# Router of a two-layer attention and expert kernel: who normalizes the last rows, and the order of searches, logits and row additions

## The edit

Four moves, with no change to what is computed. The fourth group's rows are normalized by ScalarE, behind its high parts of the third group, and no longer by VectorE. VectorE makes the third group's low parts ahead of the first search, and the fourth group's ahead of the second. TensorE runs the logits of the third and fourth groups in a row, and does one more chunk of the shared up product before it sums the ids. Two additions of finished rows to the residual move from behind `place()` into it.

```diff
--- before.py
+++ after.py
@@ -1852,6 +1852,7 @@
             high_x(1)
             logits_copy(0)
             high_x(2)
+            normed_x(3)
             logits_copy(1)
             high_x(3)
             logits_copy(2)
@@ -1877,13 +1878,6 @@
 
         @block.vector
         def _(dve):
-            def normed_x(g):
-                dve.wait_ge(router.rstd_ready, g + 1)
-                for i in range(GT):
-                    dve.wait_ge(turned, (g - 2) * GT + i + 1)
-                    dve.wait_ge(row_stored[g % 2][i], 16)
-                    router.row_on_vector(dve, kept.x, g * GT + i, xn[g % 2][:, i, :])
-
             def low_x(g):
                 for i in range(GT):
                     dve.wait_ge(hi_ready, g * GT + i + 1)
@@ -1969,11 +1963,13 @@
                 part = wide[:, 0:2 * NT, :].rearrange("p (c j) e -> p c j e", c=2)
                 on(dve.tensor_tensor(part, picked[:, :, :, :], along(base[:, :, :], 2, 1), ALU.mult))
                 on(dve.tensor_reduce(rank[:, :, :], part, AX_X, ALU.add))
+                add_rows(0, (0,))
                 on(dve.tensor_tensor(part, picked[:, :, :, :], along(along(slot_start[:, :], NT, 1), 2, 1), ALU.mult))
                 on(dve.tensor_reduce(first[:, :, :], part, AX_X, ALU.add))
 
                 on(dve.tensor_tensor(part, along(rank[:, :, :], NT, 3), along(along(tile_ends[:, 1:NT + 1], NT, 1), 2, 1),
                                      ALU.is_ge))
+                add_rows(0, (1,))
                 on(dve.tensor_reduce(skip[:, :, :], part, AX_X, ALU.add))
                 step.tick(dve.scalar_tensor_tensor(lane[:, :, :], skip[:, :, :], float(-P), rank[:, :, :], ALU.mult, ALU.add))
                 on(dve.tensor_tensor(first[:, :, :], first[:, :, :], skip[:, :, :], ALU.add))
@@ -2039,12 +2035,11 @@
             router.stats_on_vector(dve, kept.x, range(NT - 2, NT))
             router.means_on_vector(dve, NG - 1)
             low_x(1)
-            normed_x(3)
+            low_x(2)
             dve.wait_ge(set_pool, 2)
             members(0, best(0))
-            low_x(2)
+            low_x(3)
             members(1, best(1))
-            low_x(3)
             members(2, best(2))
             members(3, best(3))
             split_hidden(0, (0, 1))
@@ -2053,7 +2048,6 @@
             plan_tiles()
             split_hidden(0, (3,))
             place()
-            add_rows(0, (0, 1))
             dve.wait_ge(split.lo_ready, len(split.parts))
             number_lanes()
             add_rows(0, (2,))
@@ -2220,17 +2214,17 @@
             x_turns(3)
             turn_logits(1)
             logits_part(2)
+            logits_part(3)
             turn_logits(2)
-            logits_part(3)
             turn_logits(3)
             pe.wait_ge(logits_ready, NG)
             up_part(0, (0,))
             count_members()
             up_part(0, (1, 2, 3))
             down_part(0)
-            up_part(1, (0,))
+            up_part(1, (0, 1))
             sum_ids()
-            up_part(1, (1, 2, 3))
+            up_part(1, (2, 3))
             down_part(1, (0,))
 
             pe.wait_ge(planned, 1)
```

## The computation

```python
xt = x.reshape(B * S, H)                       # normalized rows, 2048 x 512
sh_mid = gelu(einsum('th,ehd->ted', xt, Wsh_up))
shared_out = einsum('ted,edh->th', sh_mid, Wsh_down)
probs = softmax(xt @ W_router, axis=-1)        # 16 experts
top_v, top_i = top_k(probs, 2)
gate = sum(one_hot(top_i, 16) * top_v[..., None], axis=1)
rt_mid = gelu(einsum('th,ehd->ted', xt, Wrt_up))
routed_out = einsum('ted,edh->th', rt_mid * gate[:, :, None], Wrt_down)
return x + shared_out + routed_out
```

## Baseline

| what | value |
|---|---|
| median of three executions | 1091.59 us |
| profiled execution: time, span | 1092.58 us, 1090.8 us |
| TensorE busy in the span | 921.0 us, 84% |
| VectorE, ScalarE, GpSimd busy | 732.7, 479.1, 387.8 us |
| granted TensorE clock, whole span | 0.944 |
| granted clock, 774.0 to 787.5 us | 1.00 |
| granted clock, 787.5 to 803.4 us | 0.79 |
| granted clock, 803.4 to 848.8 us | 1.00 |
| row fetches by index: issue to landing, min, median, max | 3.2, 3.6, 6.5 us |

### One profiled run, no edit

One profiled execution on the slowest core, in us unless ns is written; L12 is line 12 of the kernel. 1 busy time (PEld: TensorE's weight loads), 2 busy tenths in 40 slices (PEclk: granted clock), 3 DMA queues, 4 the chain that ended last, 5 costly groups with the idle time before them and its releaser, 6 DMA issues. The chain is left out here.

```text
span 1090.8 us, 15045 instructions
## 1 busy us (share of the span) xinstructions
PE 921.0 (84%) x4445; PEld 725.8 (67%) x4447; DVE 732.7 (67%) x1241; ACT 479.1 (44%) x847; POOL 387.8 (36%) x332
## 2 busy tenths in 40 slices
PE   1148768889999999997598789789899999999998
PEld 1137556667877778775377667567677777777676
DVE  5978988647777777775654177589857455545466
ACT  3424443248888788886233455354531000000121
POOL 4522110017877878776300000031600222222174
PEclk9968888899999999999599899979999999999999
DMA  6210100031222212220200021120402576764377
GB/s 215 85 39 0 39 1 0 1 112 54 107 75 84 106 53 106 79 80 21 86 1 0 29 78 39 34 85 1 154 29 101 190 250 226 243 243 131 108 233 230
DMA packets 37255, 102.16 MB, mean 94 GB/s; under 512 B 5136, under 2 KB 6160, under 8 KB 34640
## 3 DMA queue, kind: packets, MB, share of 16 engines
q1 hardware_dynamic: 22832, 66.76, 17.5%
q0 software_dynamic: 6320, 20.71, 6.5%
q10 hardware_dynamic: 8064, 14.21, 3.6%
HBM read 80.82 MB, written 20.84 MB: 93 GB/s over the span
## 5 line engine op out<-in xcount | busy, mean ns | idle before, releaser
L764 POOL TENSOR_TENSOR expert_hid<-expert_prod,expert_gates 128x512 f32<-128x512 f32 x128 | 212.8, 1668 | 65.8 <-DVE expert_prod L842 64.3
L842 DVE TENSOR_TENSOR expert_prod<-up,expert_relu 128x512 f32<-128x512 f32 x128 | 88.0, 688 | 72.7 <-ACT expert_relu L802 72.7
L1787 POOL DMA_INDIRECT route_rows<-xn_scratch,slot_token x47 | 44.7, 952 | 187.1 <-PE turn L2176 136.5
L797 ACT ACTIVATE expert_relu<-gate 128x512 f32<-128x512 f32 x128 | 76.5, 598 | 49.0 <-PE gate L61 48.3
L833 DVE TENSOR_TENSOR expert_hidp_lo<-expert_hid,expert_hidp_hi 128x512 fp32r<-128x512 f32 x128 | 96.1, 751 | 0.1
L1839 ACT ACTIVATE route_rows<-up 128x256 f32<-128x256 f32 x47 | 18.0, 384 | 169.9 <-PE up L2189 169.9
L2199 PE MATMUL row<-w_ring,route_rows 128*128 x188 | 88.3, 593 | 0.0
L790 ACT ACTIVATE expert_hidp_hi<-expert_hid 128x512 fp32r<-128x512 f32 x128 | 80.2, 626 | 3.9 <-POOL expert_hid L764 1.9
L802 ACT ACTIVATE expert_relu<-expert_relu 128x512 f32<-128x512 f32 x128 | 79.7, 623 | 0.1
L2025 DVE COPY route_rows<-row 128x512 f32<-128x512 f32 x47 | 32.5, 691 | 42.8 <-PE row L2199 42.8
L59 PE MATMUL gate<-latent_p_hi,expert_w_hi 128*128 128x512 f32 x128 | 52.3, 408 | 9.6 <-DVE expert_prod L842 6.5
(11 more groups left out here) (373 smaller groups left out, 2472.2 us busy)
## 6 DMA issues: line engine op xcount, KB each, us to landing
expert_gates<-gate_scratch SPq DMA_DIRECT2D x16, 1024.0 KB, 5.3
y_scratch<-route_rows ACTq DMA_DIRECT2D x47, 256.0 KB, 3.0
w_ring<-in_wrt_up SPq DMA_DIRECT2D x16, 512.0 KB, 3.9
w_ring<-in_wrt_down SPq DMA_DIRECT2D x16, 512.0 KB, 5.6
expert_raw<-in_experts SPq DMA_DIRECT2D x16, 384.0 KB, 3.0
x_rows<-in_x SPq DMA_DIRECT2D x4, 1024.0 KB, 5.4
ctx_t<-in_ctx_t SPq DMA_DIRECT2D x4, 1024.0 KB, 5.1
ctx_raw<-in_ctx_t SPq DMA_DIRECT2D x4, 1024.0 KB, 4.9
```

What stands on the lines that cost most here:

```text
L764: pool.tensor_tensor(hid[:, m % 4], prod[:, m % 2], gates[:, i, g * GW:(g + 1) * GW], ALU.mult).then_inc(hid_ready, 1)
L797: act.activation(relu[:, m % 2], gate_bank[m % 2][:, :], ACT.Relu).then_inc(relu_done, 1)
L842: dve.tensor_tensor(prod[:, m % 2], up_bank[m % 2][:, :], relu2[:, m % 2], ALU.mult).then_inc(prod_ready, 1)
L1787: pool.indirect_dma_start(rows[:, s % 2, :], None, kept.xn_dram, bass.IndirectOffsetOnAxis(slot_token[:, s:s + 1], 0)).then_inc(fetched[s ...
```

## Timing with the edit

The kernel now needs 0.88% less time.

The kernel after takes 1081.0 us, the median of five runs (1080.43 to 1082.38), beside 1091.59 us for the one before (1088.26 to 1093.04, five runs). The ratio is 0.9912, with a 95% interval of 0.9889 to 0.9935: 7 to 12 us less.

The account below looks back on a forecast made before the run. It took TensorE, working in program order into a TensorE-bound slot loop, as the bound. 1091.6 - 5.8 - 2.6 gave 1083.2 us; it predicted 1083.4 us, range 1080.0 to 1087.0.

Parts of the forecast that it names:

- First stretch: Fourth group's turns up to the first shared product: that product starts at 797.6 instead of 803.36 us, 5.8 us gained.
- the clock: After TensorE's idle, turns ran at 1.94 us per eight against 1.06 earlier; they should end by 788.8 instead of 793.9.
- rows handed to ScalarE: ScalarE, idle 2.69 us, takes the fourth group's rows at 0.73 us each; third group's low parts then end near 785.1.
- Logits of two groups in a row: On TensorE, ahead of the first shared product: 2.9 us for each group, to 794.8 us; no separate gain given.
- Second stretch: First shared product to first slot's turn: idle of 1.61 and 1.01 us filled, TensorE ends its queue 2.6 us sooner.
- the expert load: At the first two fetches, landing 3.6 us after issue: might slow them to 6.5 us, giving back 1 to 2 us.

## Afterwards

### Why the prediction was right

**The main cause.** Some 6 of the 9 us that the change gives between the first turned rows and the first slot come from the order on VectorE, and most of them from one hand-over: VectorE makes the third group's low parts (what is left of the turned rows beside their high part), which free the PSUM banks that the fourth group's turns need, ahead of the rows and the search. Before the change, 4.90 us of row normalization and a search of 2 us stood ahead of them, TensorE waited 3.44 us, and it then ran at half clock. Turning round VectorE's order alone, with the rows still on VectorE and the logits not paired, took the first shared product from 29.19 to 23.19 us after the first turned rows (1085.08 us); the whole change reaches 22.96 us. The other 3 us come from two idle times of TensorE that are filled behind the first shared product (2.85 us when run alone).

**First stretch (up to the first shared product), forecast 5.8 us, measured 6.2.** The forecast took the turns to start as soon as the second group's logits end, and to run at the full clock; both came about. With the 0.90 us added by which the stage began later in the profile before, the turns start at 786.6 us (forecast 786.6 to 787), they are done by 788.5 (788.8), and the first shared product at 797.1 (797.6). The forecast rightly counted the clock as part of the price of the wait. With VectorE's order alone turned round, TensorE's own order being that of before, the turns start 3.6 us earlier, and from them to the first shared product it takes 10.75 instead of 13.16 us, a further 2.4 us. Not all of the 2.4 us is clock, for that order also has the fourth group's low parts ahead of the second search. With the rows alone moved to ScalarE, those low parts still behind that search and the clock at 1.00, the same part took 11.76 us: its turns ran at the pace of the low parts (1.23 against 1.10 us per eight), and the fourth group's logits waited 0.49 us for theirs. So about 1.4 us of the profile before is clock, and about 1.0 us is these later hand-overs. From the first turned rows to the first slot the granted clock after the change is 1.00, against 0.50 for 5 us before.

**What the forecast did not separate.** It told the gain as rows handed to ScalarE, at 0.73 us each, after which the low parts come early, and gave the two moves one price. The handing over alone brought 3.8 of the 6.2 us (1086.4 us), the order of the low parts alone 6.0 (1085.08 us); both together, with the logits in a row, brought 6.2 (1084.32 us). Each takes the same 4.90 us out of the way, so the two can't be summed; the order also takes the search out of the way. The 2.2 us between the two single moves are the 1.0 us of later hand-overs and a start of the turns that is 1.2 us later. The later start goes with one operation of the search ahead of the low parts, which took 1.23 instead of 0.17 us beside GpSimd's work.

**Why the rows cost 4.90 us.** The forecast took that duration as it stood and gave no reason for it. It is 1.5 us a row while GpSimd makes low parts of weights, and 0.54 us without: with GpSimd held back until the rows were there, four rows took 1.91 us. That alone gave only 1.3 us (1089.55 against 1090.84 us; ratio 0.9987, interval 0.9973 to 1.0001, so not clear of none), because GpSimd's work then held up the search behind them (1.33 and 1.17 us for operations of 0.29 and 0.22). The Trainium skill, page "SBUF — State Buffer", section "Who interferes with whom", says that VectorE's single-input operations in its two-port modes, and those with two SBUF inputs, share ports with GpSimd, the latter where GpSimd's instruction reads SBUF, and that one side then waits for the other's whole instruction. The rows here agree with such a wait, though no row shows the mode of an operation: the conversion of 128x8 values took 1.23 instead of 0.17 us beside 128x512 operations of GpSimd, while VectorE's low parts, with one input in PSUM, took 1.28 us per two beside them and without them.

**Logits of two groups in a row: about nothing.** The forecast counted this within its 5.8 us without a price of its own. With VectorE's new order, the logits in a row and the rows on ScalarE, the first shared product came at 23.03 us, against 23.19 us with VectorE's new order alone. One wait for a logit copy (0.68 us) goes, but both last searches then fall behind the last logits, and the wait ahead of the first shared product grows from 0.32 to 1.10 us. The logits in a row were not run by themselves, so this 0.16 us is the price of both moves on top of the order.

**Second stretch (from there to the first slot's turn), forecast 2.6 us, measured 2.8 to 2.9.** The two row additions and the up chunk, moved alone, gave 2.85 us between the first shared product and the first slot's turn (41.31 to 38.46 us) and a ratio of 0.9973. The reason was right: TensorE's two idle times, 1.61 and 1.01 us, are filled, and the id sum keeps its distance from the first shared product (28.6 us before, 28.5 after). The additions need the chunk: with them moved and the up chunk left in its place, in one run, the first idle time came back ahead of the id sum, which waited 2.77 us and then ran at a lower clock, and the slot's turn came 1.1 us later than before. The chunk without the additions was not run.

**Why it reaches the end.** The slots are TensorE's, 3.94 us each before and after, and the first fetches land in time. The forecast feared that the expert load, moving forward, might slow them to 6.5 us and give back 1 to 2 us. The slowing came, and its price did not. Before, the second fetch was issued at 838.63 us, 3.2 us ahead of the next expert load, and landed after 3.6 us. After, it was issued at 831.72 us, 0.16 us ahead of that load, and took 6.1 us. (That the load is what slowed it was not tested.) The second slot's turn still follows the first by 3.24 us in both, for it starts 6.2 us behind that issue, where it started 9.3 us behind it before. So the fetch landed just in time, with almost nothing to spare. The moves of the first stretch alone measured a ratio of 0.9948 and those of the second 0.9973; their product is 0.992, and both together measured 0.9912.

**The remaining 2 us.** The median fell by 10.6 us where 8.4 were summed. Some 0.7 us are the two terms above being a little larger. About 0.7 us is the median of before: 33 later executions of that kernel, in two sets, had medians of 1090.90 and 1090.84 us, not 1091.59. The rest, under 1 us, was not traced. In the two profiles 0.45 us is a wait of the fourth slot for its fetched rows, which only the one before has, and parts that the change doesn't touch scatter by more than that: among eight profiles the stage began between 771.5 and 776.8 us, and from the fourth slot to the end took between 234.9 and 236.7 us.

### What to carry to other kernels

Put first in an engine's queue what frees another engine's buffers; here moving work behind the hand-over brought 6.0 us, taking it off that engine 3.8, and the first needs no other engine. A wait of TensorE can cost more than its length: behind the 3.4 us here the clock fell, which cost about 1.4 us more. A fill-in that closes one wait only helps when the next wait in the queue has work to be filled with too. And work that starts earlier brings its transfers into other company: the second fetch here had 6.2 us and took 6.1.

### What the runs showed of the hardware

A VectorE operation that waits for GpSimd shows as a longer instruction, not as idle time: rows of 128x512 took 0.54 us or 1.5 us, and the profile counted all of it as busy. Where one line's minimum and median differ threefold, what GpSimd did in the same window is the thing to look at.

TensorE's clock fell at idle times of 3.4 us (0.50 granted in the 5 us behind), 2.4 us and 2.8 us (0.68 and 0.71 in 5 us that hold most of the wait and what followed), and stayed at 1.00 behind 1.0 us ahead of the turns and 1.6 us ahead of the third row product. How long it then stayed low differed between runs with the same order: from the fourth group's turns to the first shared product TensorE took 12.67, 13.16 and 14.19 us in three of them.
